# Small copies of row numbers, destinations and record fields moved from ScalarE and VectorE to GpSimd in four stages of a four-layer graph network

### What does this kernel compute?

```python
edge_index = jnp.stack([src, dst])
x = _layernorm(x + _L0_gnn_ref(x, src, dst, L0_gnn_W, L0_gnn_b))            # segment_max(H[dst], src), concat, linear
x = _layernorm(x + _L1_gnn_ref(x, edge_index, edge_attr_50, ...))           # MLP on [x[src], x[dst], edge], segment_sum by dst
x = _layernorm(x + _L2_gnn_ref(x, edge_attr_4, edge_attr_8, ..., src, dst, node_type_4))  # products with x[src], segment_sum by dst
x = _layernorm(x + _L3_gnn_ref(x, edge_index, edge_type_2, ...))            # one of two linears of x[src] by type, segment_sum by dst, relu
```

### What was edited?

In the place and send stages and the message stages of layers 2 and 3, the small copies of 128 x 4 elements that GpSimd's transfers or later stages need are made by GpSimd itself. In each turn GpSimd first issues the four transfers of the group before, and then makes the copies of the current group, so the transfers of a group follow its copies directly in the queue. Three copies per group move in place (392 groups) and in send (416 groups), two in each of the two message stages (416 groups each). ScalarE's order of steps in layer 2 loses the copy step. In send the load of the next record buffer now waits for the copies as well.

```diff
@@ -417,6 +417,7 @@
         s_oh, s_lo, s_T, s_ohT, s_same = (ph.sems(n, DEEP) for n in ("s_oh", "s_lo", "s_T", "s_ohT", "s_same"))
         s_G, s_D, s_found, s_pos = (ph.sems(n, DEEP) for n in ("s_G", "s_D", "s_found", "s_pos"))
         s_place, s_ef, s_sent = (ph.sems(n, DEEP) for n in ("s_place", "s_ef", "s_sent"))
+        s_named = ph.sems("s_named", DEEP)
         block = ph.block()
         GT = TE // G
         ATTRS = ((a.edge_attr_50, 0, 50), (a.edge_attr_4, 50, 4), (a.edge_attr_8, 54, 8))
@@ -456,8 +457,17 @@
         @block.gpsimd
         def _(pool):
             bound = pool.to_reg(P * NT - 1)
-
-            def step(s, g, b, r):
+            pool.wait_ge(s_z, DEEP)
+
+            def step(s, g, b, r):
+                if s == 1:
+                    t = bass.ds(g * G, G)
+                    wait(pool, s_sent[b], r * 16 * G)
+                    pool.tensor_copy(pl[b][:].bitcast(I32)[:, :, C_SRC], S.src_key[:, t])
+                    pool.tensor_copy(pl[b][:, :, C_DL], S.lo_b[:, 1, t])
+                    pool.tensor_copy(pl[b][:, :, C_DL0], S.dst_lo0[:, t]).then_inc(s_named[b], 1)
+                    return
+                pool.wait_ge(s_named[b], r + 1)
                 pool.wait_ge(s_ef[b], (r + 1) * 48)
                 pool.wait_ge(s_place[b], r + 1)
                 pool.sem_inc(s_turn, 1)
@@ -465,7 +475,7 @@
                     pool.indirect_dma_start(S.records[:], bass.IndirectOffsetOnAxis(ap=place[b][:, k:k + 1], axis=0),
                                             pl[b][:, k, :], None, bounds_check=bound, oob_is_err=False
                                             ).then_inc(s_sent[b], 16)
-            runs(GT, [0], DEEP, pool, step)
+            runs(GT, [1, 0], DEEP, pool, step)
             for b in range(DEEP):
                 pool.wait_ge(s_sent[b], (GT // DEEP) * 16 * G)
 
@@ -514,9 +524,6 @@
                 if s == 0:
                     wait(act, s_sent[b], r * 16 * G)
                     act.activation(lo4[b][:], S.lo_b[:, 0, t], ACT.Copy).then_inc(s_lo[b], 1)
-                    act.activation(rec[:, :, C_SRC], S.src_key[:, t], ACT.Copy)
-                    act.activation(pl[b][:, :, C_DL], S.lo_b[:, 1, t], ACT.Copy)
-                    act.activation(pl[b][:, :, C_DL0], S.dst_lo0[:, t], ACT.Copy)
                 elif s == 1:
                     act.wait_ge(s_T[b], r + 1)
                     o, n = two_before(b, r, DEEP)
@@ -618,6 +625,7 @@
         def _(sp):
             def step(s, g, b, r):
                 wait(sp, s_sent[b], r * 16 * G)
+                wait(sp, s_src[b], r)
                 sp.dma_start(pl[b][:], rec[:, bass.ds(g * G, G), :]).then_inc(s_rec[b], 16)
             runs(GT, [0], DEEP, sp, step)
             sp.wait_ge(s_degb, 1)
@@ -634,7 +642,13 @@
             pool.memset(zb[:], 0.0).then_inc(s_lane, 1)
 
             def step(s, g, b, r):
-                pool.wait_ge(s_src[b], r + 1)
+                if s == 1:
+                    t = bass.ds(g * G, G)
+                    pool.wait_ge(s_rec[b], (r + 1) * 16)
+                    pool.tensor_copy(S.e_src[:, t], pl[b][:].bitcast(I32)[:, :, C_SRC])
+                    pool.tensor_copy(S.e_dl[:, t], pl[b][:, :, C_DL])
+                    pool.tensor_copy(S.e_dl0[:, t], pl[b][:, :, C_DL0]).then_inc(s_src[b], 1)
+                    return
                 pool.wait_ge(s_row[b], r + 1)
                 pool.sem_inc(s_turn, 1)
                 for k in range(G):
@@ -657,10 +671,6 @@
                     v.wait_ge(s_rec[b], (r + 1) * 16)
                     wait(v, s_K[b], r)
                     v.tensor_copy(key[b][:], pl[b][:, :, C_DL]).then_inc(s_key[b], 1)
-                    t = bass.ds(g * G, G)
-                    v.tensor_copy(S.e_src[:, t], pl[b][:].bitcast(I32)[:, :, C_SRC])
-                    v.tensor_copy(S.e_dl[:, t], pl[b][:, :, C_DL])
-                    v.tensor_copy(S.e_dl0[:, t], pl[b][:, :, C_DL0]).then_inc(s_src[b], 1)
                 elif s == 2:
                     if b % 4:
                         return
@@ -1597,6 +1607,13 @@
             pool.memset(one[:], 1.0).then_inc(s_pad, 1)
 
             def step(s, g, b, r):
+                if s == 1:
+                    o, n = before(b, r, NSV, DEEP)
+                    wait(pool, s_m[o], n)
+                    wait(pool, s_oh[o], n)
+                    pool.tensor_copy(ix[b % NSV][:], S.e_src[:, bass.ds(g * G, G)])
+                    pool.tensor_copy(dl[b % NSV][:], S.e_dl[:, bass.ds(g * G, G)]).then_inc(s_ix[b], 1)
+                    return
                 pool.wait_ge(s_ix[b], r + 1)
                 pool.sem_inc(s_turn, 1)
                 for k in range(G):
@@ -1613,17 +1630,11 @@
 
             def step(s, g, b, r):
                 if s == 0:
-                    o, n = before(b, r, NSV, DEEP)
-                    wait(act, s_m[o], n)
-                    wait(act, s_oh[o], n)
-                    act.activation(ix[b % NSV][:], S.e_src[:, bass.ds(g * G, G)], ACT.Copy)
-                    act.activation(dl[b % NSV][:], S.e_dl[:, bass.ds(g * G, G)], ACT.Copy).then_inc(s_ix[b], 1)
-                elif s == 1:
                     act.wait_ge(s_R[b], r + 1)
                     o, n = two_before(b, r, DEEP)
                     wait(act, s_W[o], n)
                     act.activation(hr[b % 2][0:8 * G, :], psR[0:8 * G, 0:P], ACT.Silu, scale=8 ** -0.5).then_inc(s_hr[b], 1)
-                elif s == 2:
+                elif s == 1:
                     act.wait_ge(s_T[b], r + 1)
                     o, n = two_before(b, r, DEEP)
                     wait(act, s_R[o], n)
@@ -1639,7 +1650,7 @@
                     wait(act, s_C[o], n)
                     act.wait_ge(s_gap, g * G + G)
                     act.activation(oh[b % 2][:], gap[:], ACT.Relu, scale=-1.0, bias=one[:]).then_inc(s_oh[b], 1)
-            runs(GT, [0, 1, 0, 2], DEEP, act, step)
+            runs(GT, [1, 0, 2], DEEP, act, step)
 
         @block.vector
         def _(v):
@@ -2040,25 +2051,22 @@
         def _(sp):
             sp.dma_start(b_self[:], a.L3_gnn_b_self.rearrange("(a d) -> a d", a=1).to_broadcast([P, D])).then_inc(s_b, 16)
 
-        @block.scalar
-        def _(act):
-            act.wait_ge(s_row, 2)
-
-            def step(s, g, b, r):
-                wait(act, s_C[b], r)
-                act.activation(ix[b][:], S.e_src[:, bass.ds(g * G, G)], ACT.Copy)
-                act.activation(dl[b][:], S.e_dl[:, bass.ds(g * G, G)], ACT.Copy).then_inc(s_ix[b], 1)
-            runs(GT, [0], DEEP, act, step)
-
         @block.gpsimd
         def _(pool):
-            def step(s, g, b, r):
+            pool.wait_ge(s_row, 2)
+
+            def step(s, g, b, r):
+                if s == 1:
+                    wait(pool, s_C[b], r)
+                    pool.tensor_copy(ix[b][:], S.e_src[:, bass.ds(g * G, G)])
+                    pool.tensor_copy(dl[b][:], S.e_dl[:, bass.ds(g * G, G)]).then_inc(s_ix[b], 1)
+                    return
                 pool.wait_ge(s_ix[b], r + 1)
                 pool.sem_inc(s_turn, 1)
                 for k in range(G):
                     pool.indirect_dma_start(ys[b][:, k, :], None, table,
                                             bass.IndirectOffsetOnAxis(ap=ix[b][:, k:k + 1], axis=0)).then_inc(s_got[b], 16)
-            runs(GT, [0], DEEP, pool, step)
+            runs(GT, [1, 0], DEEP, pool, step)
 
         @block.vector
         def _(v):
```

### What did one profiled run look like?

One profiled execution on the slowest core, in us unless ns is written; L12 is line 12 of the kernel. 1 busy time (PEld: TensorE's weight loads), 2 busy tenths in 40 slices (PEclk: granted clock), 3 DMA queues, 4 the chain that ended last, 5 costly groups with the idle time before them and its releaser, 6 DMA issues. The chain is left out here.

```text
span 16179.3 us, 247413 instructions
## 1 busy us (share of the span) xinstructions
PE 9474.0 (59%) x54753; PEld 7569.9 (47%) x54950; DVE 8173.1 (51%) x20048; ACT 4346.6 (27%) x13907; POOL 9110.9 (56%) x9951
## 2 busy tenths in 40 slices
PE   4555555533333368788888888666666675333333
PEld 2244444433333357677777776444444464222223
DVE  6666666633333346565656564555555543333334
ACT  6522222210000035433333333333333332000001
POOL 9866666666666643455545552455555523666664
PEclk9977777766666689899999999777777766555555
DMA  4022222222222258555555554111111121111113
GB/s 162 8 40 40 41 40 40 40 57 66 65 65 65 63 172 281 176 155 154 156 152 156 154 155 104 43 41 40 41 41 41 41 27 47 43 42 42 43 43 49
DMA packets 2004067, 1307.23 MB, mean 81 GB/s; under 512 B 1477267, under 2 KB 1755599, under 8 KB 2003970
## 3 DMA queue, kind: packets, MB, share of 16 engines
q1 hardware_dynamic: 1679682, 604.85, 15.9%
q0 software_dynamic: 324288, 701.18, 15.3%
HBM read 939.12 MB, written 372.83 MB: 81 GB/s over the span
## 5 line engine op out<-in xcount | busy, mean ns | idle before, releaser
L1113 POOL DMA_INDIRECT edge_fs<-tab_a,edge_ix x1664 | 1572.7, 945 | 1611.2 <-DVE edge_ix L1210 1118.7
L2059 POOL DMA_INDIRECT edge_ys<-tab,edge_ix x1664 | 1577.6, 948 | 1388.0 <-ACT edge_dl L2050 837.2
L1605 POOL DMA_INDIRECT edge_sv<-tab,edge_ix x1664 | 1622.8, 975 | 1298.4 <-ACT edge_dl L1620 790.8
L465 POOL DMA_INDIRECT records<-place_pl,place_place x1568 | 1577.7, 1006 | 1030.2 <-issue 990.1
L642 POOL DMA_INDIRECT by_src<-send_row,send_pl x1664 | 1661.9, 999 | 837.6 <-issue 828.3
L2103 PE MATMUL edge_psA<-edge_ys,edge_oh 128*128 128x128 f32 x3328 | 861.4, 440 | 1731.1 <-DVE edge_oh L2083 720.6
L2103 PEld LDWEIGHTS edge_psA<-edge_ys,edge_oh 128*128 128x128 f32 x3328 | 740.9, 328 | 1851.6 <-DVE agg L2092 1310.8
L735 PE MATMUL send_psX<-x_res,send_ohT 128*128 x3328 | 702.4, 377 | 1527.3 <-DVE send_ohT L679 1237.7
L1720 PE MATMUL edge_psA<-edge_oh,edge_m 128*128 128x128 f32 x6656 | 1137.2, 335 | 476.5 <-issue 273.2
L1257 PE MATMUL edge_psH<-edge_fd,edge_ohT 128*128 128x256 f32 x3328 | 1065.0, 402 | 526.3 <-ACT edge_eT L1237 238.4
L735 PEld LDWEIGHTS send_psX<-x_res,send_ohT 128*128 128x128 f32 x3328 | 612.4, 275 | 1583.9 <-issue 1583.6
(11 more groups left out here) (345 smaller groups left out, 24103.4 us busy)
## 6 DMA issues: line engine op xcount, KB each, us to landing
edge_fd<-tab_b SPq DMA_DIRECT2D x1664, 128.0 KB
max_row<-by_src SPq DMA_DIRECT2D x392, 256.0 KB
running<-max_back POOLq DMA_DIRECT2D x392, 256.0 KB
records<-count_tmpl SPq DMA_DIRECT2D x64, 858.0 KB
send_pl<-records SPq DMA_DIRECT2D x416, 132.0 KB
edge_pl<-records SPq DMA_DIRECT2D x832, 50.0 KB
place_pl<-in_edge_attr SPq DMA_DIRECT2D x390, 100.0 KB
by_src<-send_row,send_pl POOLq DMA_INDIRECT x1664
```

The lines of the kernel that those rows point to most:

```text
L465: pool.indirect_dma_start(S.records[:], bass.IndirectOffsetOnAxis(ap=place[b][:, k:k + 1], axis=0), pl[b][:, k, :], None, bounds_check=bou ...
L1113: pool.indirect_dma_start(rows[b % len(rows)][:, k, :], None, table[:], bass.IndirectOffsetOnAxis(ap=ix[b][:, k:k + 1], axis=0)).then_inc( ...
L1605: pool.indirect_dma_start(sv[b % NSV][:, k, :], None, S.tab_2[:], bass.IndirectOffsetOnAxis(ap=ix[b % NSV][:, k:k + 1], axis=0)).then_inc( ...
L2059: pool.indirect_dma_start(ys[b][:, k, :], None, table, bass.IndirectOffsetOnAxis(ap=ix[b][:, k:k + 1], axis=0)).then_inc(s_got[b], 16)
```

### How fast was the old version?

| what | value |
|---|---|
| time, median of 3 | 13732.87 us (13711.35 to 13739.74) |
| span of the profiled execution | 16179.3 us |
| GpSimd (POOL) busy | 9110.9 us, 56% |
| VectorE (DVE) busy | 8173.1 us, 51% |
| ScalarE (ACT) busy | 4346.6 us, 27% |
| TensorE (PE) busy | 9474.0 us, 59% |
| place: first to last transfer start | 751.2 to 3317.9 us |
| send: first to last transfer start | 3338.6 to 5828.1 us |
| message stage, layer 2 | 10185.1 to 13104.2 us |
| message stage, layer 3 | 13523.8 to 16085.5 us |

### Did it help?

The kernel now needs 9.6% more time.

The changed kernel takes 15,039.82 us (median of 4 runs, 15,035.31 to 15,047.07) against 13,734.62 us before: 1,305 us slower, a ratio of 1.0957 (95% interval 1.0944 to 1.0970). The forecast of 14,200 us had the direction right and fell short of the size; the time lies above its range.

The account below looks back on a forecast made before the run. The prediction took GpSimd's own queue as the limit in place, send and layer 3, with slack in layer 2. Copy costs of 157, 166, 125 and half of 125 us, about 510 us, led to 14,200 us, between 13,780 and 14,480.

Parts of the forecast that it names:

- GpSimd's own queue is the limit in place, send and layer 3, at 1.27 us a transfer: Place, send, layer 3's message stage: GpSimd's queue limits; 1.27 us between transfer starts, 1,990 to 2,110 us per stage.
- The copies stand in the same queue and aren't hidden, 0.40 us for three and 0.30 us for two: Copies add to GpSimd's queue each group: place 157 us, send 166 us, layer 3 125 us, layer 2 half of 125.
- Layer 2 has slack, as GpSimd waits on ScalarE for 790.8 us, so only half counts: Layer 2's message stage: GpSimd's queue has slack from waiting 790.8 us on ScalarE, so half of 125 us counts.
- The step that sank the number: All four stages: a group's transfers come right behind its copies; the sum, about 510 us, counted only the copies.
- The outer bound: All four stages: copies don't overlap and their completion is waited for; three cost 0.6 us or more, 730 us in all.
- The way to a faster kernel: Both message stages: waits for ScalarE (790.8 and 837.2 us) are real, GpSimd's copies end them; about 13,500 us; faster: 0.15.

### Why was the prediction wrong in size, and right in direction?

The main cause: in three of the four stages (place and the message stages of layers 2 and 3) GpSimd's transfers wait for a copy that GpSimd has only just ended. The order of its queue is transfers of the group before, copies of this group, transfers of this group, so nothing lies between a copy and the wait for it. From the end of the last copy to the start of the first transfer 0.79 to 0.90 us pass, against 0.15 us where the copy waited for is a group old. Swapping only the order within a turn, copies first and then the transfers of the group before, took the kernel from 15,039.8 to 14,250.6 us: 789 of the 1,305 us are this wait. The rest is the copies themselves: with the order swapped the kernel still took 509 us more than before. Adding the same wait to send, which had none, cost 320 us and moved its idle time behind the copies from 0.16 to 0.84 us.

- "GpSimd's own queue is the limit in place, send and layer 3, at 1.27 us a transfer": right. With these stages as before, most transfers follow one another every 1.25 to 1.28 us, across groups too. The stages take 2,087, 2,189 and 2,090 us, 1.33, 1.32 and 1.26 us a transfer on average, so send took some 80 us more than the 2,110 us that were foreseen at most. The long gaps in the first trace were indeed its own: the same code showed none of them in another execution. So what was put into the queue reached the end.
- "The copies stand in the same queue and aren't hidden, 0.40 us for three and 0.30 us for two": right in kind, and the total is close partly by luck. With the wait out of the way the copies alone cost 152, 123, 129 and 90 us in place, send, layer 2 and layer 3 by the traces, and 509 us in all by the clock, where 157, 166, 62 and 125 us, some 510 us, had been forecast. That the totals agree hides errors that cancel, send and layer 3 too dear and layer 2 too cheap. The copies start 0.13 us apart, and the idle 0.30 us before a transfer shrinks to 0.15 us behind a copy.
- "Layer 2 has slack, as GpSimd waits on ScalarE for 790.8 us, so only half counts": this step failed. That wait came from the stretched profile. With ScalarE's copies in an undisturbed execution it was 2.5 us, and the change in layer 2 alone cost 407 us. The forecast had discounted the stretching in three stages and believed it in layer 2.
- The step that sank the number: the wait for a fresh copy was priced at nothing in the sum, which came to 14,240 us with it left out. The outer bound named the wait, but priced only copies that don't overlap, 0.6 us for three and 730 us in all, and no time between the end of a copy and the start of the transfer. A group really became longer by about 1.11 us in place (434 / 392), 0.95 us in layer 2 and 0.87 us in layer 3. The price stood in the trace of before. In the message stage of layer 1 VectorE writes the row numbers and ends GpSimd's wait 583 times, and the transfer starts 0.78 us (median) behind the end of VectorE's instruction. By estimate, 0.78 us in place of the 0.15 us behind an older copy, times 1,224 groups, is 770 us; the wait measured 789 us.
- The way to a faster kernel, that copies by GpSimd would end real waits for a busy ScalarE, did not occur: there were no such waits to end.

The Trainium skill, GPSIMD Engine Reference, section Instruction dispatch, says that an instruction's completion holds back what waits on its semaphore and does not hold back the next Pool instruction. The traces agree: 0.16 us behind the copies without the wait, 0.84 us with it in the same stage. The Trainium skill's Perfetto Trace Analysis, section GPSIMD Engine Instruction, puts the spreading of the semaphore update behind the end that the profiler reports, so such a delay would show as idle time between two instructions. It can be only a small part of what is seen here: the one GpSimd operation that is no transfer and waits for the GpSimd instruction just before it starts 0.16 us behind that one's end.

So the traces point to the transfer and not to the copy: the delay is 0.78 us behind VectorE, 0.80 us in one wait behind ScalarE, and 0.79 to 0.90 us behind GpSimd itself. What GpSimd does in that time is open. In the code a semaphore is raised between the wait and the first transfer, and no run separated it from the transfer's own preparation.

### What carries over to other kernels?

When the engine that limits a stage issues transfers back to back, a small operation moved into its queue is paid in the stage's time (509 us here for 4,088 copies), and taking it off an engine that nobody waits for gave nothing back here. If an operation must go there, put at least one group's transfers between it and the wait for it, and look at the order of steps within a turn as well as at the lag: a lag of one with the wrong order leaves no distance at all. A wait that is met late costs a transfer its own 0.8 us whichever engine meets it, so look for its price in any stage of the same trace where another engine ends such waits. Look also whether the profiled execution's span matches the timed one before a wait in it is taken as slack.

### What was not expected of the hardware?

- An indirect transfer of GpSimd whose wait is met late starts 0.78 to 0.90 us behind what met it: 0.78 us behind VectorE (median of 583 waits in the trace of before), 0.80 us behind ScalarE (one wait), 0.87 us behind GpSimd's own copy in place (340.9 / 391). When four transfers lie between the copy and the wait it is 0.15 us (59.1 / 385). The copy itself has a span of 0.2 us.
- A GpSimd operation that is no transfer started 0.16 us behind the GpSimd fill that it waited for (one wait).
- Copies of 128 x 4 elements on GpSimd overlap in the records: 0.19 to 0.21 us long, 0.13 us from start to start.
- A trace of the same program can be stretched by 2,446 us (16,179.3 against 13,732.87 us) through gaps in GpSimd's queue, in place mostly about 3 us long, attributed to "issue" and in layers 2 and 3 to ScalarE, while other executions of the same stages show none. No run explains these gaps.
